# Gather and sum of edge rows: four row buffers, three one-hot buffers, flags three half steps ahead

## The diff under test

`rows` gets four buffers and `hot` three; `is_low` keeps two, but VectorE makes the flags three half steps ahead of the sum in place of one, and ScalarE the weighted one-hots two ahead in place of one. VectorE reads the eight block numbers of a half step in a block, ahead of that half step's flags and sums, where it read each just ahead of its addition. The slots of a window of eight half steps are loaded and converted three half steps earlier. Room for the buffers comes from the mixer: `attnT` and `hT` share the buffer of `xnT`, `tmp` that of `qneg`, `vaug` that of `h1`, and `h1b` and `mixed` are written in place, over `h1` and `fin`. With that the addition to `h1` moves two half steps later, behind its transposes, and the wait for the last store of the result moves ahead of the first write of `fin`. The order in which the experts' weights are prepared starts with 2, 0, 1 in place of 1, 0, 2.

```diff
...
 NG = (NE + NB * (ROOM + P - 1)) // P
 STEPS_G = -(-NG // HALF)
 NG = STEPS_G * HALF
+ROWS = 4
+HOTS = 3
+AHEAD_HOT = HOTS - 1
+AHEAD_LOW = AHEAD_HOT + 1
 WIN = 8
 NWIN = -(-STEPS_G // WIN)
 NPART = 4

...
         t_dst = [alloc(early, f"t_dst{a}", [P, WT], I32) for a in range(2)]
         t_low = [alloc(early, f"t_low{a}", [P, WT], BF16) for a in range(2)]
         t_w = [alloc(early, f"t_w{a}", [P, WT]) for a in range(2)]
-        rows = [alloc(early, f"rows{h}", [P, HALF, D]) for h in range(2)]
-        hot = [alloc(early, f"hot{h}", [P, HALF, P]) for h in range(2)]
+        rows = [alloc(early, f"rows{h}", [P, HALF, D]) for h in range(ROWS)]
+        hot = [alloc(early, f"hot{h}", [P, HALF, P]) for h in range(HOTS)]
         is_low = [alloc(early, f"is_low{h}", [P, P, HALF], BF16) for h in range(2)]
         iota_x = alloc(early, "iota_x", [P, P, HALF], BF16)
         nought = alloc(early, "nought", [P, 2 * (P + 4)])

...
         xnT = alloc(early, "xnT", [P, KC, GB * P])
         qneg = alloc(early, "qneg", [P, KC, GB * P])
         qphi = alloc(early, "qphi", [P, KC, GB * P])
-        attnT = alloc(early, "attnT", [P, KC, GB * P])
-        tmp = alloc(early, "tmp", [P, GB, D])
+        attnT = xnT
+        tmp = qneg[:, :, :].rearrange("p c n -> p (c n)").rearrange("p (t d) -> p t d", d=D)
         fin = alloc(early, "fin", [P, GB, D])
         h1 = alloc(early, "h1", [P, GB, D])
-        hT = alloc(early, "hT", [P, KC, GB * P])
-        h1b = alloc(early, "h1b", [P, GB, D])
-        mixed = alloc(early, "mixed", [P, GB, D])
+        hT = xnT
         uT = alloc(early, "uT", [P, FC, GB * P])
         iota_g = uT[:, 0:4, :].rearrange("p a n -> p (a n)")[:, 0:NG]
         gflags = uT[:, 4:8, :].rearrange("p a n -> p (a n)")[:, 0:NG]
         kraw, kneg, krelu, kphi = tmp[:, 0:2, :], tmp[:, 2:4, :], fin[:, 0:2, :], fin[:, 2:4, :]
-        vaug = mixed[:, :, :].rearrange("p t d -> p (t d)")[:, 0:2 * KC * (P + 4)].rearrange("p (a c e) -> p a c e", a=2, c=KC)
+        vaug = h1[:, :, :].rearrange("p t d -> p (t d)")[:, 0:2 * KC * (P + 4)].rearrange("p (a c e) -> p a c e", a=2, c=KC)
         R = alloc(early, "R", [P, NB + 1, D])
         early.close()
 

...
         agg_stored = sem("agg_stored")
         scattered = [sem(f"scattered{k}") for k in range(2)]
         raw_in = [sem(f"raw_in{k}") for k in range(2)]
-        gathered = [[sem(f"gathered{h}{q}") for q in range(UNITS)] for h in range(2)]
+        gathered = [[sem(f"gathered{h}{q}") for q in range(UNITS)] for h in range(ROWS)]
         stage_in = [sem(f"stage_in{k}") for k in range(4)]
         group_in = [sem(f"group_in{k}") for k in range(2)]
         v_stored = [sem(f"v_stored{k}") for k in range(2)]

...
         SCAT_ALL = NQ * CH // STREAMS * 16
         STORES = 16 * (FULL + 1)
 
-        ORDER = (1, 0, 2, 5, 6, 7, 3, 4)
+        ORDER = (2, 0, 1, 5, 6, 7, 3, 4)
 
         def blocks(g):
             return GB if g < FULL else 1

...
                 row = g * (GB * P)
                 sp.wait_ge(mix_done, g + 1)
                 sp.dma_start(resid[row:row + blocks(g) * P, :].rearrange("(t p) d -> p t d", p=P),
-                             mixed[:, 0:blocks(g), :]).then_inc(resid_stored, 16)
+                             fin[:, 0:blocks(g), :]).then_inc(resid_stored, 16)
 
             for s in range(STEPS_G + 2):
                 for b in kv_at(s):

...
                     if b % GB == 0 and g == FULL + 1:
                         sp.wait_ge(kxn_done, g)
                         load_x(xa, 0, GB, xa_in)
-                if s % WIN == 5 and s // WIN + 3 < NWIN + 1:
+                if s % WIN == 2 and s // WIN + 2 < NWIN:
                     load_slots(s // WIN + 2)
                 for g in range(FULL + 1):
                     if local(g, s) == -1:

...
             pool.iota(iota_g, [[1, NG]], base=0, channel_multiplier=0, allow_small_or_imprecise_dtypes=True).then_inc(iota_done, 1)
 
             for s in range(STEPS_G):
-                a, h = s // WIN % 2, s % 2
+                a, h = s // WIN % 2, s % ROWS
                 if s % WIN == 0:
                     pool.wait_ge(conv_done, s // WIN + 1)
                 for j in range(HALF):
-                    if j % 2 == 0 and s >= 2:
-                        pool.wait_ge(summed, (s - 2) * UNITS + j // 2 + 1)
+                    if j % 2 == 0 and s >= ROWS:
+                        pool.wait_ge(summed, (s - ROWS) * UNITS + j // 2 + 1)
                     col = s % WIN * HALF + j
                     pool.indirect_dma_start(
                         out=rows[h][:, j, :], out_offset=None, in_=support,

...
             pe.wait_ge(dest_done, 1)
 
             def sum_half(s):
-                h = s % 2
+                h, o = s % ROWS, s % HOTS
                 pe.wait_ge(hot_done, s + 1)
                 for q in range(UNITS):
-                    pe.wait_ge(gathered[h][q], (s // 2 + 1) * 32)
+                    pe.wait_ge(gathered[h][q], (s // ROWS + 1) * 32)
                     if s:
                         pe.wait_ge(carried, (s - 1) * HALF + (q + 1) * 2)
                     for t in range(2):
-                        last = pe.matmul(ps[q][:, t * D:(t + 1) * D], lhsT=hot[h][:, q * 2 + t, :], rhs=rows[h][:, q * 2 + t, :],
+                        last = pe.matmul(ps[q][:, t * D:(t + 1) * D], lhsT=hot[o][:, q * 2 + t, :], rhs=rows[h][:, q * 2 + t, :],
                                          start=True, stop=True)
                     last.then_inc(summed, 1)
 

...
                     act.activation(w_all[:, e, 0, n, :], stage[a][:, n, :], ACT.Copy).then_inc(whi_done, 1)
 
             def weigh_edges(s):
-                a, h = s // WIN % 2, s % 2
+                a, h, o = s // WIN % 2, s % 2, s % HOTS
                 act.wait_ge(is_low_done, s + 1)
                 act.wait_ge(conv_done, s // WIN + 1)
-                if s >= 2:
-                    act.wait_ge(summed, (s - 1) * UNITS)
+                if s >= HOTS:
+                    act.wait_ge(summed, (s - HOTS + 1) * UNITS)
                 for k in range(HALF):
                     col = s % WIN * HALF + k
-                    last = act.activation(hot[h][:, k, :], is_low[h][:, :, k], ACT.Copy, scale=t_w[a][:, col:col + 1])
+                    last = act.activation(hot[o][:, k, :], is_low[h][:, :, k], ACT.Copy, scale=t_w[a][:, col:col + 1])
                 last.then_inc(hot_done, 1)
 
             def keys(b):

...
                 act.activation(krelu[:, b % 2, :], kraw[:, b % 2, :], ACT.Relu).then_inc(kexp_done, 1)
 
             copy_transposed(0, GB, (4, 5), ktr_done, xnT, ktrc_done)
-            weigh_edges(0)
+            for s in range(AHEAD_HOT):
+                weigh_edges(s)
             for s in range(STEPS_G):
-                if s + 1 < STEPS_G:
-                    weigh_edges(s + 1)
+                if s + AHEAD_HOT < STEPS_G:
+                    weigh_edges(s + AHEAD_HOT)
                 for b in kv_at(s):
                     keys(b)
                     if b % GB == GB - 1:

...
                 dve.tensor_tensor(out=is_low[h][:, :, :], in0=iota_x[:, :, :],
                                   in1=t_low[a][:, None, col:col + HALF].to_broadcast([P, P, HALF]), op=ALU.is_equal).then_inc(is_low_done, 1)
 
-            def carry_on(s):
+            def places(s):
+                return [dve.value_load(dest_i[0:1, g:g + 1], min_val=0, max_val=NB) for g in range(s * HALF, s * HALF + HALF)]
+
+            def carry_on(s, where):
                 for q in range(UNITS):
                     for t in range(2):
                         g = s * HALF + q * 2 + t
-                        where = dve.value_load(dest_i[0:1, g:g + 1], min_val=0, max_val=NB)
-                        there = R[:, ds(where, 1), :].rearrange("p a d -> p (a d)")
+                        there = R[:, ds(where[q * 2 + t], 1), :].rearrange("p a d -> p (a d)")
                         if g:
                             dve.wait_ge(carried, g)
                         if t == 0:

...
             def finish(g, nb):
                 seq(layer_norm(g, nb, fin, fmv, frs, std2_done, (4, 5), fin))
                 dve.wait_ge(xf_in, g * 16 + 16)
-                if g:
-                    dve.wait_ge(resid_stored, g * 16)
-                dve.tensor_tensor(out=mixed[:, 0:nb, :], in0=fin[:, 0:nb, :], in1=xf[:, 0:nb, :], op=ALU.add).then_inc(mix_done, 1)
+                dve.tensor_tensor(out=fin[:, 0:nb, :], in0=fin[:, 0:nb, :], in1=xf[:, 0:nb, :], op=ALU.add).then_inc(mix_done, 1)
 
             for s in range(STREAMS):
                 dve.wait_ge(scattered[s], SCAT_ALL)

...
             convert(0)
             dve.wait_ge(iota_done, 1)
             select(0)
+            select(1)
             dve.tensor_scalar(out=gflags[0:NB, :], in0=iota_g[0:NB, :], scalar1=gcol[0:NB, 0:1],
                               scalar2=None, op0=ALU.is_ge).then_inc(flags_done, 1)
             dve.memset(vaug[:, :, :, P:P + 1], 1.0)

...
```

(21 more changed lines are left out.)

## The program it belongs to

```python
xn = _layernorm(x)
# graph convolution: for edge i, row src[i] gets edge_weight[i] * support[dst[i]]
support = xn @ weight
msgs = edge_weight[:, None] * support[dst]
agg = segment_sum(msgs, src, num_segments=6250)
gnn = relu(agg + bias + xn)
# mixer: 8 heads of 32, phi(x) = where(x > 0, x + 1, exp(x))
q, k, v = xn @ Wq + bq, xn @ Wk + bk, xn @ Wv + bv
kv = einsum('blhd,blhe->bhde', phi(k), v)
out = (phi(q) @ kv) / (phi(q) @ sum(phi(k)) + 1e-6)
h = layernorm(xn + out @ Wo + bo)
mix = layernorm(h + relu(h @ W1 + b1) @ W2 + b2)
x = x + gnn + mix
# experts: the two best of 8 by softmax of their logits
xe = layernorm(layernorm(x))
x = x + sum(w_e * (gelu(xe @ W1[e] + b1[e]) @ W2[e] + b2[e]))
```

## Baseline

| | before |
|---|---|
| time, median of 3 runs | 3844.35 us (3841.72 to 3870.53) |
| time of the profiled execution | 3840.43 us |
| span of the profile | 3838.7 us |
| granted TensorE clock, mean over the span | 0.792 of full speed |
| TensorE matmuls busy | 2685.0 us (70%) |
| VectorE busy | 2347.8 us (61%) |
| GpSimd busy | 2222.7 us (58%) |
| ScalarE busy | 1258.9 us (33%) |
| first and last gather start | 695.9 us, 3182.4 us |

### One profiled run, no edit

How to read it: one execution, slowest core, us unless ns; L and a number is a source line. 1 busy time by engine, 2 the same in 40 slices (tenths; PEclk the granted TensorE clock), 3 DMA queues, 4 the chain that set the end, 5 groups by cost and what they waited for, 6 DMA issues and landing times. The chain is left out here.

```text
span 3838.7 us, 46784 instructions
## 1 busy us (share of the span) xinstructions
PE 2685.0 (70%) x10870; PEld 1991.8 (52%) x10870; DVE 2347.8 (61%) x5310; ACT 1258.9 (33%) x2681; POOL 2222.7 (58%) x2110
## 2 busy tenths in 40 slices
PE   5888887566665676676676685775775754688886
PEld 2676776344443454454454453553553543567775
DVE  7999999244443545546546555556556446778864
ACT  0112110233433343343343343333333332444432
POOL 2455555556666666666666666666666662445552
PEclk8666665678877787888897887887887875899998
DMA  3111110434333434434434443444444349455544
GB/s 119 37 32 37 32 33 13 90 98 104 93 98 97 96 98 103 101 101 109 100 102 101 99 106 94 101 110 99 101 102 99 90 134 239 117 140 121 117 86 110
DMA packets 418876, 370.29 MB, mean 96 GB/s; under 512 B 248648, under 2 KB 357232, under 8 KB 418256
## 3 DMA queue, kind: packets, MB, share of 16 engines
q0 software_dynamic: 105424, 247.55, 25.6%
q1 hardware_dynamic: 304720, 110.37, 12.3%
q10 hardware_dynamic: 8496, 9.75, 0.7%
HBM read 299.09 MB, written 74.81 MB: 97 GB/s over the span
## 5 line engine op out<-in xcount | busy, mean ns | idle before, releaser
L764 POOL DMA_INDIRECT rows<-support,t_dst x1624 | 1595.3, 982 | 896.1 <-issue 440.6
L927 PE MATMUL ps<-rows,hot 128*128 128x256 f32 x3248 | 993.2, 465 | 631.0 <-ACT hot L1241 283.2
L1564 DVE TENSOR_TENSOR R<-R,ps 128x256 f32 x1624 | 682.8, 420 | 1148.4 <-issue 512.4
L927 PEld LDWEIGHTS ps<-rows,hot 128*128 128x128 f32 x3248 | 736.0, 235 | 881.5 <-issue 439.0
L1241 ACT ACTIVATE hot<-is_low,t_w 128x128 f32<-128x128 bf16 x1624 | 692.6, 511 | 668.3 <-DVE is_low L1551 474.4
L738 POOL DMA_INDIRECT slots<-rec,st_pos x224 | 322.5, 1440 | 342.2 <-issue 196.9
L871 PE MATMUL ps<-spread,piece 128*104 128x96 bf16 x1568 | 306.2, 372 | 53.7 <-DVE spread L1473 53.6
L871 PEld LDWEIGHTS ps<-spread,piece 128*104 128x104 bf16 x1568 | 301.4, 286 | 65.1 <-DVE spread L1473 34.6
L808 POOL DMA_INDIRECT total<-y_w,zt x105 | 166.7, 1588 | 243.6 <-DMA total<-y_w,zt 166.1
L1051 PE MATMUL ps<-w_all,h_s 128*128 x1260 | 179.0, 292 | 48.3 <-DVE h_s L1888 42.7
L1051 PEld LDWEIGHTS ps<-w_all,h_s 128*128 128x128 f32 x1260 | 162.3, 193 | 75.0 <-issue 72.6
(11 more groups left out here) (262 smaller groups left out, 3301.8 us busy)
## 6 DMA issues: line engine op xcount, KB each, us to landing
rows<-support,t_dst POOLq DMA_INDIRECT x1624
zt<-routed SPq DMA_DIRECT2D x105, 134.0 KB
xa<-in_x SPq DMA_DIRECT2D x24, 512.0 KB
out<-total SPq DMA_DIRECT2D x1, 6250.0 KB, 22.3
xin<-in_x SPq DMA_DIRECT2D x12, 512.0 KB
support<-sup_sb ACTq DMA_DIRECT2D x12, 512.0 KB
xf<-in_x SPq DMA_DIRECT2D x12, 512.0 KB
xnb<-xb SPq DMA_DIRECT2D x12, 512.0 KB
```

Source lines behind the costliest of these rows:

```text
L764: pool.indirect_dma_start(out=rows[h][:, j, :], out_offset=None, in_=support, in_offset=bass.IndirectOffsetOnAxis(ap=t_dst[a][:, col:col + ...
L927: last = pe.matmul(ps[q][:, t * D:(t + 1) * D], lhsT=hot[h][:, q * 2 + t, :], rhs=rows[h][:, q * 2 + t, :], start=True, stop=True)
L1564: dve.tensor_tensor(out=there, in0=there, in1=ps[q][:, t * D:(t + 1) * D], op=ALU.add).then_inc(carried, 1)
```

## Timing with the edit

Change in run time: +3.7%.

The kernel became slower: 3988.42 us (median of 10 runs, 3977.47 to 4010.91) against 3845.78 us (10 runs, 3819.77 to 3870.53) for the kernel before on the same chips. The ratio is 1.0374, with a 95% interval of 1.0343 to 1.0404, or 142.6 us more.

A forecast was written before the change was run, and what follows sets the result against it. The prediction took the gather stage as bounded by TensorE at 2170 us, close above GpSimd's 2036 us. A stage of about 2200 us, 285 us less, gave 3560 us, range 3440 to 3710 us.

The forecast's parts named there:

- 285 us: Gather stage: forecast saving from deeper row buffers and earlier flags and one-hots, leaving a stage of about 2200 us.
- The reads: VectorE in the gather stage: reading row numbers in a block relieves TensorE's 143.4 us wait for emptied banks.
- its rival: Gather stage: banks, new waits and block reads lose up to 0.3 us per half step; about 3900 us, chance 0.04.
- the new waits: Shared buffers: waits for the dense groups that, with the banks, would keep TensorE at its old pace; no separate size.
- The sum for TensorE: Gather stage: without 229 us of one-hot waits in 1800 us, TensorE needs roughly 87% of the stage, 2170 us.
- The wait for the banks: TensorE, middle 1800 us of the gather stage: 143.4 us waiting for VectorE, relieved only by reading in a block.
- GpSimd's waits: Gather stage: four row buffers let GpSimd run on through dense bursts, so its 375.4 us of waits can go.
- The parts held to cost nothing: Additions moved on VectorE and the shared buffers: a change of under 10 us.

## Afterwards

### Why the prediction was wrong

The main cause of the measured outcome is the reading of eight block numbers in a block. Put alone into the kernel before, it made it 174.8 us slower (4022.42 us against 3847.6 us, ratio 1.0441). With everything else of the change kept and only the reads put back, each just ahead of its addition, the kernel took 3889.19 us, 99 us less than the changed one. The rest of the 142.6 us, about 40 us, came with the rings of row buffers and one-hots and the earlier flags, which were to bring 285 us. The parts do not simply add up: beside single reads the rings and earlier flags lost 39 us (3850.48 to 3889.19 us), beside the block they took back 34 us of its cost (4022.42 us for the block alone, 3988.42 us with them). In no run did they bring anything near the 285 us.

- **The reads.** The prediction took the block of reads as a relief: only it, it said, would let VectorE empty the sums' banks sooner. That is the step with the wrong sign, and its sum gave the reads no price. A read is a load, a register operation and a range check in VectorE's queue, by their medians 0.299 + 0.183 + 0.023 us, and eight of them held the queue for 4.97 us (median of the half steps). Single reads ran for the most part beneath VectorE's operations (573.5 of the 925.3 us of their records in the kernel before); eight in a row stood ahead of the flags and of all additions of the half step, mostly bare (154.3 of 897.6 us lay beneath an operation). VectorE's idle time ahead of the additions fell by 793.5 us (1148.4 to 354.9), and 946.4 us rose ahead of the flags (0.9 to 947.3): 153 us more, and TensorE, which needs the banks emptied, waited 654.2 us for the additions in place of 211.4 us. The prediction had this in its rival, together with the banks and the new waits, at a chance of 0.04 and priced at up to 0.3 us a half step; measured were 142.6 / 203 = 0.70 us for the whole change, and 174.8 / 203 = 0.86 us for the block alone.
- **The sum for TensorE.** It said that without the waits for one-hots TensorE would need 87% of the gather stage, and expected a stage of about 2200 us in place of 2486.5 us. That subtracts one engine's wait and assumes that nothing takes its place. With single reads and the rings kept the wait for one-hots did go (283.2 to 14.9 us), but the wait for the additions rose from 211.4 to 417.5 us, and the idle time ahead of the sums went only from 631.0 to 602.5 us; from the first gather to the last the stage took 2520.4 us, not 2200. Flags and additions come from the same VectorE stream, in the same half step, and in the order of the program: in the trace of the kernel before one group of flags and eight additions take turns, as the program has them, and the trace with the block of reads added (4027.6 us in place of 3838.7) shows the same 5310 operations of VectorE in the same order, and so the 10870 matmuls, ScalarE's 2681 operations and GpSimd's 2110. Who no longer waits for the one waits for the other. The wait for the banks, which the prediction named as the one that no ring deepens, was not a fixed remainder: it grew as the other went. Whether more banks would have paid is not shown, since no run had them.
- **GpSimd's waits.** That four row buffers would free GpSimd from its 375.4 us of waits for TensorE fell: with four row buffers as the only ring it waited 394.2 us, with the whole change 553.5 us. So the waits were not bursts that a deeper buffer evens out: GpSimd's own work and issue need 10.0 us a half step, while a half step took 12.2 us in the kernel before, so the consumers are slower in the mean.
- **The parts held to cost nothing.** The shared buffers and the operations moved for them: 3850.48 us, ratio 1.0015 (0.9991 to 1.0039). That was right.
- **How far the reads go.** With no reads at all, sums going to fixed blocks, the kernel with rings took 3730.36 us and without them 3744.04 us. So the reads are worth over 100 us even when single (3889.19 us with rings, 3850.48 us without), and the rings little even without them. With rings and no reads TensorE still waited 401.7 us for additions, and VectorE stood idle for 970.3 us ahead of them; by the program they wait for each other there, through banks that hold a single half step.

What stays open is the loss of about 40 us that the rings and earlier flags bring when the reads are single. The row ring alone lost 0.57% (0.27% to 0.88%), about half of it; the one-hot ring and the earlier flags without it were not run. The profiles point to TensorE's clock: from the first gather to the start of the last sum, the kernel with the shared buffers alone took 2509.0 us with 1691.6 us of matmuls at a mean granted clock of 0.80 of full speed, and the kernel with single reads, rings and earlier flags 2542.8 us with 1724.8 us of matmuls, 5550 and 5549 of them, at 0.78 (both are means over stretches that the trace records at 1.0 or at 0.5; those at 0.5 come to 1009.6 and 1102.0 us). So the 34 us that the stage grew by equal the 33 us by which the matmuls were busy for longer, and TensorE's idle time stayed. That this is the cause is not shown: of the four runs of the latter kernel the one with a clock of 0.784 over the span took as long (3888.29 us) as those with 0.776 and 0.777 (3889.11 to 3892.8 us), and why the clock was lower is open.

VectorE's busy share misleads here: it went from 61% to 59% as VectorE became the engine that TensorE waited for (211.4 us before, 654.2 us after), since the profile does not count register reads as busy (5310 counted instructions with the reads and without them). The measurement decides.

### What to carry to other kernels

A register read is work of the queue that this profile's busy share does not show (here 0.505 us a read, by the medians of its three instructions): count its instructions in the engine's own queue, and keep each read where a long operation runs above it; here the reads collected ahead of the work lay mostly bare (17% of their time beneath an operation, against 62% when single). Before a wait is taken off a sum, ask which wait would end next, and on which engine: if the same engine ends both in the order of the program, little is gained (here 28.5 us of TensorE's idle time ahead of the sums). Compare what producer and consumer need in the mean before a ring is deepened: here the consumers were the slower ones (12.2 us a half step against 10.0 us), and GpSimd's wait stayed (375.4 us with two row buffers, 394.2 us with four).

### What the runs showed of the hardware that was not expected

VectorE's queue has slow spells. In the changed kernel the range check of a read takes 23 ns by its median, but up to 1399 ns. Between the first and the last gather, counted from the trace's records, 319 of the queue's own instructions in the kernel before took between 640 and 760 ns, 222 us in all, in the kernel with the shared buffers alone 408, 284 us, and in the kernel with single reads and rings 454, 316 us; with the reads in a block there were fewer, 232 in the changed kernel, 162 us. In the two kernels without reads there was none, although the queue still ran some 990 semaphore instructions there, a kind of which 35 were slow in the kernel before. Such spells can be part of the "issue" ahead of the additions. They do not set the time by themselves: the shared buffers alone had 62 us more of them than the kernel before, at the same time (ratio 1.0015). Why they happen, and why their amount differs between kernels with the same reads, was not found out.
